# Two gated decoder layers on one core: the attention stage's staging transfers reordered over two queues, and the last stage's transposes moved from TensorE to DMA

## Chip, cores and metric

The kernel runs on one NeuronCore of one Trainium2 chip. The metric is the device time of one execution in microseconds (us); the time of a version is the median of its runs.

## Reference

The inputs are `x` and `ctx`, 128 batches of 128 rows by 256 columns in float32, a key mask, four gates and the weights of two layers.

```python
x = x + tanh(g_xattn[0]) * L0_xattn(LN(x), ctx, ctx, mask)   # 16 heads of 16, softmax attention over masked keys
x = x + tanh(g_ffn[0])   * L0_ffn(LN(x))                     # 8 experts, top 1, capacity 1.25, 256 -> 1024 -> 256
x = x + tanh(g_xattn[1]) * L1_xattn(LN(x), ctx, ctx)         # delays from a spectral correlation, values gathered
x = x + tanh(g_ffn[1])   * L1_ffn(LN(x))                     # below

h = gelu(LN(x) @ ternary(W_fc).T)                            # 256 -> 1024
y = layernorm(h, ln_w, ln_b) @ ternary(W_proj).T             # 1024 -> 256
```

`ternary` rounds a weight, divided by its mean magnitude, to -1, 0 or 1.

## The kernel before

All 128 batches stay in SBUF as `xres` in float32, and the stages run one after the other. Each stage is a block in which every engine has its own instruction stream and waits on semaphores; the order of work on each engine is written out by hand. Two stages are touched by the change.

**Attention stage (`cross_attention`).** The streams walk over slots `s`, one batch a slot, four slots in one turn of the loop (`slots`, L161). In slot `s`, TensorE computes the scores of batch `s+1` (`scores`, L481, whose matmuls are L491), the turned scores of batches `s-1` and `s` (`scores_turned`, L495, matmuls L505), the values and the turned inputs of later batches, the weighing with exponents (L546, L550), the projection of queries in even slots and of keys in odd slots for the batch pair that comes up two to three slots later (`project`, L566), and the output projection. VectorE takes the maxima of the scores (L722), the inputs' low parts (L743), the reciprocals (L760), the low parts of the projections (L772), the residual (L708) and two sets of row statistics. ScalarE takes the exponents (L647), copies from PSUM and the high parts of the projections (L681). GpSimd computes the two inverse deviations.

Queries and keys of a pair of batches go through DRAM, to be laid out by head. A projection (`stg`) is held as a bfloat16 high part, written by ScalarE in `project_high` (L676), and a bfloat16 low part, written by VectorE in `project_low` (L769). `write_stage` (L388), on SyncE's queue, waits for the low part (`sl`) and issues three writes of 128 KB to `stacked` (L392): the high part twice, the low part once. In every even slot `read_stacks` (L395) waits until all writes have landed, then issues four reads of 192 KB into `qst` and `kst` (L402) and one small read of mask rows into `kst` (L404). TensorE's `scores` waits for all five in the odd slot that follows (`stl`, L483). SyncE's queue also carries, in this order within a slot: the two small copies of the row maxima (`place_max`, L413, issues at L417), the reads of the pair, the loads of `x` and `ctx` and the clearing of `parts` (`load`, L420), a small copy over the mask rows (`drop_mask`, L408), and `write_stage`.

```python
            for s, r, j in slots(sp, n):
                if inside(s, n): place_max(Batch(r, j, 0))
                if r % 2 == 0 and inside(s + 2, n): read_stacks(s, Batch(r, j, 2))
                if inside(s + AHEAD_LOAD, n): load(Batch(r, j, AHEAD_LOAD))
                if inside(s + 1, n): drop_mask(Batch(r, j, 1))
                if inside(at.b, n): write_stage(s, which, at)
```

**Last stage (`ternary_ffn`).** The streams walk over 32 steps `q` of 512 rows (four batches). In a step the hidden layer is made in eight chunks `f` of 128 columns: `hidden` (TensorE, L1843), Gelu (ScalarE, L1923), high part (ScalarE, L1927), low part (VectorE, L2034), square (ScalarE, L1929), sums of pairs of chunks (VectorE, L2039, called `pair_rows`), and `back` (TensorE, L1855), three chunks behind. `half_sum` (L1874) adds the rows of two halves of a step for the layer norm after Gelu; the second half's call stands after chunk 1 of the next step and waits for the last `pair_rows`. The input of step `q+1` is normalised by VectorE (`normalise`, L2024, at chunk 0), turned by TensorE in two calls (`turn`, L1832, after chunks 2 and 4) through one PSUM bank, and split into a high part (ScalarE, `high`, L1915) and a low part (VectorE, `low_part`, L2030) at chunks 3 and 5, which give `xT`. Row statistics of step `q+2` come at chunk 5 (`stats`, L2011, L2017). GpSimd computes the deviations and adds the last term of the output (`finish`, L1973); SyncE stores 512 KB a step (L1999).

Of the kernel before, what the change touches and what calls it, by code (L numbers as in the profile page):

```python
# [8 lines left out]
BF16 = mybir.dt.bfloat16  # L9
# [6 lines left out]
P = 128  # L16
# [173 lines left out]
def cross_attention(nc, ctx, K):  # L190
# [172 lines left out]
    zeroed, wrote = sem("zeroed"), sem("stage_written")  # L363
# [7 lines left out]
    WRITES, READS, NEGS = 3, 5, 3  # L371
# [11 lines left out]

    with nc.Block() as block:

        @block.sync
        def _(sp):
            def write_stage(s, which, at):  # L388
                sp.wait_ge(sl, s + 5)
                for i, part in enumerate(((0, 0, 1), (0, 1, 0))[which]):  # L390
                    to = K.stacked[which, bass.ds(at.pair, 1), :, i * DH:(i + 1) * DH, :]
                    sp.dma_start(to.rearrange("o t d (b x) -> (o d b) t x", x=2 * PT),  # L392
                                 stg[:, part].rearrange("p m k -> p (m k)")).then_inc(wrote, 16)

            def read_stacks(s, at):  # L395
                sp.wait_ge(wrote, 16 * WRITES * (s + 4))
                if not first(at.pair, 2):
                    sp.wait_ge(stmm, 4 * at.pair - 4)
                for which, stack in enumerate((qst, kst)):
                    for tt in range(2):  # L400
# [3 lines left out]
                sp.dma_start(kst[ROWS:ROWS + 65:64, at.buf, :, :],  # L404
                             bass.AP(tensor=K.mask_rows.tensor, offset=at.pair * PT, ap=[[0, 2], [0, NB], [1, PT]])
                             ).then_inc(stl[at.buf], 16)
# [23 lines left out]
            for s, r, j in slots(sp, n):  # L430
# [3 lines left out]
                if r % 2 == 0 and inside(s + 2, n):  # L434
                    read_stacks(s, Batch(r, j, 2))
# [9 lines left out]
        def _(pool):  # L445
# [12 lines left out]
            def after(b):  # L458
# [6 lines left out]
                pool.tensor_tensor(rs2[:, :], ve2[:, :], K.half[:, :], ALU.pow).then_inc(rs2s, 1)  # L465
                pool.sem_inc(K.passed, 1)
                pool.tensor_copy(norm(b, 0), mv2[:, 0:1]).then_inc(ln2s, 1)
                pool.wait_ge(rs2s, b + 1)
                pool.sem_inc(K.passed, 1)
# [165 lines left out]
        def _(act):  # L635
# [39 lines left out]

            def project_high(s, which):  # L676
                act.wait_ge(pj, s + 5)
                if not first(s + 4, 1):
                    act.wait_ge(wrote, 16 * WRITES * (s + 4))
# [5 lines left out]
            for s, r, j in slots(act, n):  # L685
# [13 lines left out]
                if inside(at.b, n):  # L699
                    project_high(s, which)  # L700
                if inside(s + AHEAD_STATS, n):
                    normalise_in(s + AHEAD_STATS)

        @block.vector
        def _(dve):
# [63 lines left out]
            def project_low(s, which):  # L769
                dve.wait_ge(sh, s + 5)  # L770
                for m in range(DC):
# [1004 lines left out]
def ternary_ffn(nc, ctx, K):  # L1776
# [15 lines left out]
    def sem(name):  # L1792
# [6 lines left out]
    xh = sb("xh", [P, SC, D])  # L1799
    xT = sb("xT", [P, 2, 2, DC, G], BF16)  # L1800
# [10 lines left out]
    tbank, sbank, hb, yb = banks[0], banks[1], banks[2:4], banks[4:8]  # L1811
    (bns, mvs, ves, rss, xhs, tmm, th, tl, hmm, hfs, hqs, hh, hl, used, halves, s12s, sum_mm, m12s, msqs, vars_,
     ve2s, rs2s, cas, cbs, o1, o2, o3, stored, shares, hps, patterned) = (sem(x) for x in (
        "bn", "mv", "ve", "rs", "xhat", "t_mm", "t_high", "t_low", "h_mm", "h", "h_square", "h_high", "h_low",
# [8 lines left out]
    with nc.Block() as block:  # L1823

        @block.tensor
        def _(pe):
            def turn(q, c):
                pe.wait_ge(xhs, q + 1)
                if c or not first(q, 1):
                    pe.wait_ge(tl, DC * q + c)  # L1830
                for s in range(SC):
                    mm = pe.transpose(tbank[:, s * P:(s + 1) * P], xh[:, s, c * P:(c + 1) * P], K.ident[:, :])  # L1832
                mm.then_inc(tmm, 1)

            def hidden(q, p, f):
                if f == 0:
                    pe.wait_ge(tl, DC * (q + 1))
# [49 lines left out]
            turn(0, 0)  # L1887
            turn(0, 1)
            for q, p, h in steps(pe, nq):
                for f in range(FC):  # L1890
                    hidden(q, p, f)
# [10 lines left out]
                    if f in (2, 4) and not last(q, nq, 1):  # L1902
                        turn(q + 1, (f - 2) // 2)
# [6 lines left out]
        def _(act):  # L1910
            def high(q, p, c):
                act.wait_ge(tmm, DC * q + c + 1)
                if c == 0 and not first(q, 2):
                    act.wait_ge(hmm, (q - 1) * FC)
# [293 lines left out]
```

## Time and profile before

| | |
|---|---|
| Time of three runs | 3646.52, 3646.55, 3657.11 us; median 3646.55 us |
| Profiled execution | 3666.31 us; span from first to last instruction 3664.7 us |
| Attention stage in the span | about 35 to 1360 us |
| Last stage in the span | 3029 to 3665 us |
| TensorE busy over the span | 3061.6 us (84%) |
| VectorE busy | 2371.3 us (65%) |
| ScalarE busy | 1676.5 us (46%) |
| GpSimd busy | 1053.6 us (29%) |

The profile is of one execution. Engine names in rows: PE is TensorE's matmuls, PEld its weight loads, DVE VectorE, ACT ScalarE, POOL GpSimd, SP SyncE, and a q behind a name is that engine's sequencer (SPq issues DMAs). Matmuls overlap, so their busy times add up to more than the time they hold the engine. PEclk is the granted clock of TensorE as a share of 2.4 GHz; 0.5 is 1.2 GHz. An idle time in square brackets is that of the engine just ahead of the instruction, with what ended it.

### The profile page before, as it was taken

The numbers are of one execution on the slowest core, as the hardware profiler recorded it, in microseconds if no ns is written. First come the engines' busy times: TensorE is split into PE (matmuls) and PEld (weight loads), VectorE is DVE, ScalarE is ACT, GpSimd is POOL, SyncE is SP. The second block draws the span as 40 slices with busy tenths as digits, with TensorE's granted clock in tenths as the row PEclk, the third lists the DMA queues.
The fourth block names the chain that finished last, engine by engine and source line by source line (L and its number), as shares of the span: only waits on it lengthen the run. The fifth ranks groups of instructions, "written<-read, shape, count | busy, mean of one in ns | idle before, by whom it ended". The sixth has DMA issues, their size and how long they took to land. (4 is left out here: it accounts for less than half of the span.)

```text
span 3664.7 us, 91872 instructions
## 1 busy us (share of the span) xinstructions
PE 3061.6 (84%) x29146; PEld 2171.3 (59%) x29326; DVE 2371.3 (65%) x5252; ACT 1676.5 (46%) x3317; POOL 1053.6 (29%) x1862
## 2 busy tenths in 40 slices
PE   3888888888888880159999999997998898999998
PEld 2666666666666660036666666664665795565565
DVE  3888888888888878722222222225776337999997
ACT  1444545444544433522222222223554237888886
POOL 2222222212222215731101111005775802333333
PEclk8999999999999985579999999998999999999999
DMA  3444444444444423232223222112332550000001
GB/s 95 115 130 117 125 122 122 124 115 125 121 125 114 128 60 106 98 97 70 59 61 79 70 70 59 47 41 83 107 108 84 131 150 13 29 29 29 23 29 35
DMA packets 342489, 315.15 MB, mean 86 GB/s; under 512 B 127315, under 2 KB 317782, under 8 KB 342358
## 3 DMA queue, kind: packets, MB, share of 16 engines
q1 hardware_dynamic: 305142, 244.18, 25.2%
q0 software_dynamic: 16096, 48.25, 4.2%
q10 hardware_dynamic: 21120, 20.97, 1.8%
q8 instruction: 82, 1.34, 0.2%
q14 instruction: 49, 0.40, 0.0%
HBM read 164.73 MB, written 125.99 MB: 79 GB/s over the span
## 5 line engine op out<-in xcount | busy, mean ns | idle before, releaser
L1215 PE MATMUL d_hb<-d_tT,d_w 128*128 128x512 bf16 x1820 | 454.8, 385 | 145.1 <-DMA d_tT<-parts 107.9
L1273 DVE SCALAR_TENSOR_TENSOR d_hT<-d_hb,d_hT 128x512 bf16<-128x512 f32 x320 | 221.2, 691 | 543.9 <-ACT d_hT L1253 543.9
L1227 PE MATMUL d_yb<-d_w,d_hT 128*128 128x256 bf16 x3840 | 458.4, 273 | 0.0
L1253 ACT ACTIVATE d_hT<-d_hb 128x512 bf16<-128x512 f32 x320 | 191.0, 597 | 550.2 <-PE d_hb L1215 532.7
L1227 PEld LDWEIGHTS d_yb<-d_w,d_hT 128*128 128x128 bf16 x3840 | 375.7, 98 | 94.7
L1215 PEld LDWEIGHTS d_hb<-d_tT,d_w 128*128 128x128 bf16 x1920 | 186.6, 99 | 333.0 <-issue 135.4
L647 ACT ACTIVATE a_pT<-a_st,a_maddT 128x1024 f32<-128x1024 f32 x256 | 285.1, 1114 | 173.4 <-PE a_st L505 173.4
L722 DVE TENSOR_REDUCE a_negm<-a_s 128x8 f32<-128x1024 f32 x256 | 311.7, 1218 | 37.1 <-PE a_s L491 36.7
L1855 PE MATMUL h_bank<-h_wp,h_hT 128*128 128x256 bf16 x2048 | 265.1, 273 | 0.7 <-DVE h_hT L2034 0.7
L1843 PE MATMUL h_bank<-h_xT,h_wf 128*128 128x512 bf16 x945 | 249.6, 381 | 8.2 <-issue 2.9
L1855 PEld LDWEIGHTS h_bank<-h_wp,h_hT 128*128 128x128 bf16 x2048 | 200.3, 98 | 78.1 <-DVE h_hT L2034 1.0
L760 DVE RECIPROCAL a_coT<-a_pv 128x256 f32<-128x256 f32 x128 | 224.9, 1757 | 15.6 <-PE a_pv L550 14.6
L2034 DVE SCALAR_TENSOR_TENSOR h_hT<-h_hf,h_lnw,h_hT 128x512 bf16<-128x512 f32 x256 | 203.7, 805 | 37.8 <-ACT h_hT L1927 37.8
L674 ACT ACTIVATE a_tT<-a_f 128x256 f32<-128x256 f32 x128 | 49.0, 383 | 387.9 <-PE a_f L563 387.9
L461 POOL TENSOR_SCALAR a_ve<-a_mv 128x1 f32<-128x1 f32 x128 | 24.4, 190 | 653.9 <-DVE a_mv L717 653.9
L1409 POOL DMA_INDIRECT e_eo<-eout,e_at x128 | 128.3, 1002 | 264.4 <-DVE e_at L1496 229.5
L491 PE MATMUL a_s<-a_kst,a_qst 49*128 49x128 bf16 x2048 | 107.4, 227 | 106.0 <-DMA a_kst<-mask_rows 94.3
L1195 POOL CAST d_w<-d_staging 128x2048 bf16<-128x2048 f32 x14 | 26.4, 1884 | 582.1 <-PE d_yb L1227 538.2
L1927 ACT ACTIVATE h_hT<-h_hf,h_lnw 128x512 bf16<-128x512 f32 x256 | 184.8, 722 | 15.7 <-PE h_bank L1855 0.8
L505 PE MATMUL a_st<-a_qst,a_kst 51*128 51x128 bf16 x2048 | 109.5, 229 | 87.1 <-DMA a_qst<-a_nm 86.8
L1923 ACT ACTIVATE h_hf<-h_bank 128x512 f32<-128x512 f32 x256 | 150.2, 587 | 61.5 <-PE h_bank L1843 61.3
L546 PE MATMUL a_pv<-a_pT,a_vz 128*32 128x128 f32 x4096 | 172.0, 289 | 0.9 <-ACT a_pT L647 0.9
(292 smaller groups left out, 6625.9 us busy)
## 6 DMA issues: line engine op xcount, KB each, us to landing
stacked<-a_stg SPq DMA_DIRECT2D x384, 128.0 KB, 2.1
a_qst<-stacked SPq DMA_DIRECT2D x128, 192.0 KB
a_kst<-stacked SPq DMA_DIRECT2D x128, 192.0 KB
parts<-a_zeros SPq DMA_DIRECT2D x128, 160.0 KB, 2.5
eout<-d_ys ACTq DMA_DIRECT2D x40, 512.0 KB
xres<-x SPq DMA_DIRECT2D x128, 128.0 KB
a_cin<-ctx SPq DMA_DIRECT2D x128, 128.0 KB
e_cin<-ctx SPq DMA_DIRECT2D x128, 128.0 KB
```

Of the source, the lines that this page charges most:

```text
L546: pe.matmul(pvbank[32 * i:32 * i + 32, u * P:(u + 1) * P], vz[:, buf, h, :], pT[:, u, tt, i, :], start=tt == 0, stop=tt == 1)
L647: act.activation(pT[:, u].rearrange("p t i k -> p (t i k)"), stbank[:, :], ACT.Exp, bias=maddT[:, bass.ds(b, 1)]).then_inc(exps, 1)
L722: dve.tensor_reduce(negm[:, :, u * half:(u + 1) * half], sbank[:, :].rearrange("p (t i k) -> p t i k", t=2, i=half), AX.X, ALU.max, negate ...
L760: dve.reciprocal(coT[:, :], pvbank[:, D:2 * D]).then_inc(rds, 1)
L1215: mm = pe.matmul(bank[:, 0:G], w1[:, ep, wp, c * FF + f * P:c * FF + (f + 1) * P], tT[:, p, tp, c, :], start=k == 0, stop=k == 5)
L1227: mm = pe.matmul(yb[s][:, 0:D], hT[:, f % RING, hp, s * P:(s + 1) * P], w2[:, ep, wp, f * D:(f + 1) * D], start=f == 0 and hp == 0 and wp ...
L1253: act.activation(hT[:, f % RING, 0, :], hb[f % 2][:, 0:G], ACT.Relu).then_inc(hh, 1)
L1273: dve.scalar_tensor_tensor(hT[:, f % RING, 1, :], hb[f % 2][:, 0:G], 0.0, hT[:, f % RING, 0, :], ALU.max, ALU.subtract).then_inc(hl, 1)
L1843: mm = pe.matmul(hb[f % 2][:, :], wf[:, c, f * P:(f + 1) * P], xT[:, p, part, c, :], start=k == 0, stop=k == 3)
L1855: mm = pe.matmul(y_of(p, s), hT[:, f % RH, part, s * P:(s + 1) * P], wp[:, f, :], start=f == 0 and part == 0 and s % 2 == 0, stop=f == FC ...
L1927: act.activation(hT[:, f % RH, 0, :], hf[:, f, :], ACT.Copy, scale=lnw[:, f:f + 1]).then_inc(hh, 1)
L2034: dve.scalar_tensor_tensor(hT[:, f % RH, 1, :], hf[:, f, :], lnw[:, f:f + 1], hT[:, f % RH, 0, :], ALU.mult, ALU.subtract).then_inc(hl, 1)
```

## The change

In the attention stage:

- The high part's first copy is written from ScalarE's queue (`write_first`, behind `project_high` and ahead of `normalise_in`), its second copy from SyncE's queue as soon as the high part is there (`sh`), and the low part from SyncE's queue when `sl` comes. Each of the three has its own semaphore. `project_high` waits for the two high writes of the slot before, `project_low` for its low write.
- The mask rows' read is issued ahead of the four stack reads (`read_masks`), and before the wait for the writes.
- On GpSimd the copy of the second mean waits for the second deviation.

In the last stage:

- TensorE's `turn` goes. ScalarE and VectorE split the normalised rows in SBUF into `xp` (high and low, 1024 elements a row of 128 partitions, one instruction each); SyncE writes `xp` to `parts` in DRAM (`keep`, 512 KB) and reads it back with four transposing DMAs a step (`turn`), one step ahead.
- On VectorE `stats(q+2)` moves from chunk 5 to chunk 0, `normalise` is done for `q+2` at chunk 3, `low_part(q+2)` at chunk 5. On ScalarE `high(q+2)` and the store of step `q-2` stand at chunk 4. On GpSimd `deviation(q+2)` goes ahead of `deviation2(q-1)`.
- The store of the output moves from SyncE's queue to ScalarE's.

```diff
             def write_stage(s, which, at):
+                sp.wait_ge(sh, s + 5)
+                sp.sem_inc(K.passed, 1)
+                sp.dma_start(image(which, at, SECOND[which]), staged(0)).then_inc(wrote_second, 16)
                 sp.wait_ge(sl, s + 5)
-                for i, part in enumerate(((0, 0, 1), (0, 1, 0))[which]):
-                    to = K.stacked[which, bass.ds(at.pair, 1), :, i * DH:(i + 1) * DH, :]
-                    sp.dma_start(to.rearrange("o t d (b x) -> (o d b) t x", x=2 * PT),
-                                 stg[:, part].rearrange("p m k -> p (m k)")).then_inc(wrote, 16)
+                sp.sem_inc(K.passed, 1)
+                sp.dma_start(image(which, at, LOW[which]), staged(1)).then_inc(wrote_low, 16)
+
+            def read_masks(at):
                 if not first(at.pair, 2):
                     sp.wait_ge(stmm, 4 * at.pair - 4)
+                    sp.sem_inc(K.passed, 1)
+                sp.dma_start(kst[ROWS:ROWS + 65:64, at.buf, :, :], ...).then_inc(stl[at.buf], 16)
+            def read_stacks(s, at):
+                sp.wait_ge(wrote_first, 16 * (s + 4))
+                sp.wait_ge(wrote_second, 16 * (s + 4))
+                sp.wait_ge(wrote_low, 16 * (s + 4))
                 ...                                    # the four reads
-                sp.dma_start(kst[ROWS:ROWS + 65:64, at.buf, :, :], ...).then_inc(stl[at.buf], 16)
...
                 if r % 2 == 0 and inside(s + 2, n):
+                    read_masks(Batch(r, j, 2))
                     read_stacks(s, Batch(r, j, 2))
...
+            def write_first(s, which, at):
+                act.wait_ge(sh, s + 5)
+                act.dma_start(image(which, at, 0), staged(0)).then_inc(wrote_first, 16)
...
                     project_high(s, which)
+                    write_first(s, which, at)
...
@@ ternary_ffn, TensorE @@
-            def turn(q, c):
-                pe.wait_ge(xhs, q + 1)
-                if c or not first(q, 1):
-                    pe.wait_ge(tl, DC * q + c)
-                for s in range(SC):
-                    mm = pe.transpose(tbank[:, s * P:(s + 1) * P], xh[:, s, c * P:(c + 1) * P], K.ident[:, :])
-                mm.then_inc(tmm, 1)
-                    pe.wait_ge(tl, DC * (q + 1))
+                    pe.wait_ge(turned[p], 64 * (h + 1))
@@ ScalarE @@
+            def high(q):
+                act.wait_ge(xhs, q + 1)
+                if not first(q, 1):
+                    act.wait_ge(kept, 16 * q)
+                act.activation(xp[:, :, 0, :], xh[:, :, :], ACT.Copy).then_inc(th, 1)
+            def store(q):
+                act.wait_ge(o3, SC * q + SC)
+                act.dma_start(outv[bass.ds(q, 1)].rearrange("a p s d -> p (a s) d"), osb[:, :, :]
+                              ).then_inc(stored, 16)
-                    if f in (3, 5) and not last(q, nq, 1):
-                        high(q + 1, 1 - p, (f - 3) // 2)
+                    if f == 4 and not last(q, nq, 2):
+                        high(q + 2)
+                    if f == 4 and not first(q, 2):
+                        store(q - 2)
                     chunk(q, f)
@@ SyncE @@
+            def keep(q):                               # waits th, tl
+                sp.dma_start(K.parts[bass.ds(q * G, G), :].rearrange("(s p) d -> p s d", p=P),
+                             xp[:, :, :, :].rearrange("p s a d -> p s (a d)")).then_inc(kept, 16)
+            def turn(q, p):                            # waits kept, and hmm of step q-2
+                for part in range(2):
+                    for c in range(DC):
+                        at = part * D + c * P
+                        sp.dma_start(xT[:, p, part, c, :], K.parts[bass.ds(q * G, G), at:at + P], transpose=True
+                                     ).then_inc(turned[p], 16)
+            keep(0)
+            turn(0, 0)
+            keep(1)
+            for q, p, h in steps(sp, nq):
+                if not last(q, nq, 1):
+                    turn(q + 1, 1 - p)
+                if not last(q, nq, 2):
+                    keep(q + 2)
@@ VectorE @@
+            def low_part(q):
+                dve.tensor_tensor(xp[:, :, 1, :], xh[:, :, :], xp[:, :, 0, :], ALU.subtract).then_inc(tl, 1)
-                    if f == 0 and not last(q, nq, 1):
-                        normalise(q + 1)
+                    if f == 0 and not last(q, nq, 2):
+                        stats(q + 2)
+                    if f == 3 and not last(q, nq, 2):
+                        normalise(q + 2)
                     if f == 4 and not first(q, 1):
                         moments(q - 1)
-                    if f in (3, 5) and not last(q, nq, 1):
-                        low_part(q + 1, 1 - p, (f - 3) // 2)
                     if f == 5 and not last(q, nq, 2):
-                        stats(q + 2)
+                        low_part(q + 2)
```

## Rows read from the trace of the kernel before

**Rows 1.** Windows, slots: length, busy PE PEld DVE ACT POOL, PEclk, DMA share, GB/s.

```profile
700.68:709.67 8.99, 7.53 (x122) 5.88 (x116) 8.18 (x17) 4.78 (x8) 2.15 (x7) 1.00 0.54 137
709.67:720.81 11.14, 9.33 (x130) 7.31 (x130) 8.31 (x17) 5.30 (x10) 2.06 (x7) 0.85 0.35 110
720.81:730.32 9.51, 7.89 (x130) 6.30 (x130) 8.37 (x18) 4.58 (x9) 2.12 (x7) 1.00 0.53 132
...
188.50:198.15 9.65, 7.95 (x130) 6.29 (x130) 8.23 (x17) 5.07 (x10) 2.06 (x7) 1.00 0.42 126
```

**Rows 2.** Line L708, one instruction a slot: first and last start.

```profile
L708 DVE SCALAR_TENSOR_TENSOR xres<-a_o,gates,xres x119: 472/474/484, 125.8 to 1320.2; 128x256 f32 x115, 128x256 f32<-128x256 f32 x4
```

**Rows 3.** Waits, 100 to 1300 us: us in total, times, longest.

```profile
PE a_s L491 <- DMA a_kst<-mask_rows: 85.3, 58, 2.7
DVE a_xT L743 <- ACT a_xT L660: 81.8, 59, 1.8
PE a_st L505 <- DMA a_qst<-a_nm: 79.8, 67, 1.9
```

**Rows 4.** Timeline of SyncE's queue in an even slot: start, us, issues.

```profile
700.95 2.12 SPq L392 DMA_DIRECT2D stacked<-a_stg  x3
703.18 1.44 SPq L417 DMA_DIRECT2D a_qst<-a_nm  x2
704.88 0.87 SPq L402 DMA_DIRECT2D a_qst<-stacked  x2
705.85 0.87 SPq L402 DMA_DIRECT2D a_kst<-stacked  x2
706.93 0.59 SPq L404 DMA_DIRECT2D a_kst<-mask_rows  x1
```

**Rows 5.** Timeline, TensorE at the start of two odd slots.

```profile
189.61 0.40 PE L491 MATMUL a_s<-a_kst,a_qst 49*128 49x128 bf16 x8 [1.12 <-DMA a_kst<-mask_rows]
...
710.90 0.47 PE L491 MATMUL a_s<-a_kst,a_qst 49*128 49x128 bf16 x8 [1.23 <-DMA a_kst<-mask_rows]
```

**Rows 6.** Timeline, ScalarE behind its last activation of an even slot.

```profile
709.78 0.27 ACT L640 ACTIVATE a_nm<-a_f 32x128 bf16<-32x128 f32 x1 [0.45 <-PE a_f L603]
```

**Rows 7.** Expert stage, 1550 to 2350 us: transposing DMAs, min/median/max ns of an issue.

```profile
L1174 SPq DMA_TRANSPOSE d_tT<-parts x144: 1122/1178/2206, 1584.9 to 2347.0; - x144
```

**Rows 8.** DMA issues of the last stage: count, KB, us to landing.

```profile
out<-h_osb SPq DMA_DIRECT2D x32, 512.0 KB, 2.9
```

**Rows 9.** Timeline of VectorE, one step of the last stage.

```profile
3343.26 1.22 DVE L2039 TENSOR_TENSOR h_hf<-h_hf 128x512 f32<-128x512 f32 x1
...
3345.97 2.20 DVE L2024 TENSOR_SCALAR h_xh<-xres,h_mv,h_rs 128x256 f32 x4
...
3353.72 0.75 DVE L2034 SCALAR_TENSOR_TENSOR h_hT<-h_hf,h_lnw,h_hT 128x512 bf16<-128x512 f32 x1 [0.62 <-ACT h_hT L1927]
3354.72 0.69 DVE L2030 TENSOR_TENSOR h_xT<-h_bank,h_xT 128x512 bf16<-128x512 f32 x1 [0.25 <-ACT h_xT L1915]
3355.33 1.39 DVE L2011 BATCH_NORM_STATS2 h_st<-xres 128x6 f32 x4
3356.64 0.41 DVE L2017 BATCH_NORM_AGGREGATE h_mv<-h_st 128x2 f32<-128x6 f32 x4
...
3362.34 1.22 DVE L2039 TENSOR_TENSOR h_hf<-h_hf 128x512 f32<-128x512 f32 x1
```

**Rows 10.** Timeline of ScalarE at chunk 4 of the same step.

```profile
3352.33 0.60 ACT L1923 ACTIVATE h_hf<-h_bank 128x512 f32<-128x512 f32 x1 [0.67 <-PE h_bank L1843]
3352.96 0.72 ACT L1927 ACTIVATE h_hT<-h_hf,h_lnw 128x512 bf16<-128x512 f32 x1
```

**Rows 11.** Line L1772, VectorE beside GpSimd: min/median/max ns.

```profile
L1772 DVE SCALAR_TENSOR_TENSOR xres<-g_bank,gates,xres x128: 482/484/485, 2861.8 to 3027.7; 128x256 f32 x124, 128x256 f32<-128x256 f32 x4
```

**Rows 12.** Timeline, start of the last stage.

```profile
3032.56 1.38 DVE L2024 TENSOR_SCALAR h_xh<-xres,h_mv,h_rs 128x256 f32<-128x256 f32 x4 [1.43 <-POOL h_rs L1959]
...
3039.58 1.91 PE L1843 MATMUL h_bank<-h_xT,h_wf 128*128 128x512 bf16 x4 [1.81 <-DVE h_xT L2030]
```

More of the change, by code:

```diff
@@ L382, in projection, with image, staged @@
         return which, Batch(r, j, 4 - which)
+    SECOND, LOW = (1, 2), (2, 1)
+    def image(which, at, i):
+        return K.stacked[which, bass.ds(at.pair, 1), :, i * DH:(i + 1) * DH, :].rearrange(
+            "o t d (b x) -> (o d b) t x", x=2 * PT)
+    def staged(part):
+        return stg[:, part].rearrange("p m k -> p (m k)")
     with nc.Block() as block:
@@ L770, in project_low @@
                 dve.wait_ge(sh, s + 5)
+                if not first(s + 4, 1):
+                    dve.wait_ge(wrote_low, 16 * (s + 4))
                 for m in range(DC):
@@ L1826, in _, with hidden @@
         def _(pe):
[L1827 to L1835 removed]
+            def hidden(q, p, h, f):
                 if f == 0:
[L1837 removed]
+                    pe.wait_ge(turned[p], 64 * (h + 1))
                 if f >= 2 or not first(q, 1):
@@ L1886, in _ @@
             pe.wait_ge(shares, 10)
-            turn(0, 0)
-            turn(0, 1)
             for q, p, h in steps(pe, nq):
                 for f in range(FC):
-                    hidden(q, p, f)
+                    hidden(q, p, h, f)
                     if f >= LAG:
@@ L1901, in _ @@
                         half_sum(q, 0)
-                    if f in (2, 4) and not last(q, nq, 1):
-                        turn(q + 1, (f - 2) // 2)
             for f in range(FC - LAG, FC):
@@ L1910, in _ @@
         def _(act):
[L1911 to L1914, printed above, removed]
-                act.activation(xT[:, p, 0, c, :], tbank[:, :], ACT.Copy).then_inc(th, 1)
+            def high(q):
[7 more added lines that the diff above has]
+                              ).then_inc(stored, 16)
             def chunk(q, f):
@@ L1945, in _ @@
                         sum_out(q - 1)
+            store(nq - 2)
             sum_out(nq - 1)
+            store(nq - 1)
+            act.wait_ge(stored, 16 * nq)
         @block.gpsimd
@@ L1985, in _ @@
             for q, p, h in steps(pool, nq):
-                if not first(q, 1):
-                    deviation2(q - 1)
                 if not last(q, nq, 2):
@@ L2026, in normalise @@
                 ins.then_inc(xhs, 1)
-            def low_part(q, p, c):
-                dve.wait_ge(th, DC * q + c + 1)
-                dve.tensor_tensor(xT[:, p, 1, c, :], tbank[:, :], xT[:, p, 0, c, :], ALU.subtract).then_inc(tl, 1)
+            def low_part(q):
+                dve.wait_ge(th, q + 1)
+                if not first(q, 1):
+                    dve.wait_ge(kept, 16 * q)
+                dve.tensor_tensor(xp[:, :, 1, :], xh[:, :, :], xp[:, :, 0, :], ALU.subtract).then_inc(tl, 1)
             def chunk(q, f):
```

56 lines of the change are left out of this document (33 added, 23 removed).

## The prediction

> **What bounds the kernel now.** I read the page first, for the stretches in which an engine is full, then for each of the two changed stages the waits, the windows and the timelines.
>
> In the attention stage VectorE sets the pace. A slot begins with its residual (L708); 118 slots take 125.8 to 1320.2 us, so a pair of slots takes 20.24 us [rows 2]. An even slot is 8.99 or 9.51 us long and VectorE is busy for 8.2 to 8.4 us of it; the odd slot between them took 11.14 us with the same busy time of 8.31 us [rows 1]. So about 2 us of each pair are a hole in an odd slot. With even slots at (8.99 + 9.51) / 2 = 9.25 us, the mean odd slot is 20.24 - 9.25 = 10.99 us.
>
> The waits name the hole: TensorE stands at the scores (L491) for the last read of a pair, 85.3 us in 58 times, 1.47 us each, and VectorE then waits for the inputs' high part 59 times [rows 3]. It has two parts. TensorE starts 1.23 us after the slot's beginning (709.67) in one case and 1.11 us after it (188.50) in the other [rows 1, 5], nearly the same; but the first slot is 11.14 us long at a mean clock of 0.85 and the second 9.65 us at 1.00. So 1.49 - 0.12 = 1.37 us is TensorE at 1.2 GHz behind the stall, and only the rest is the stall. Ahead of that fall TensorE had stood twice within a slot: at the turned scores (L505) for the small copies of the maxima, 79.8 us in 67 times, and at L491 [rows 3].
>
> Why the reads are late is SyncE's queue in the even slot. When the low part is there it issues three writes (2.12 us), then the maxima's copies (1.44), then at 704.88 the four reads and at 706.93 the mask rows [rows 4]; TensorE is released at 710.90 [rows 5]. The queue is behind by its own issue time.
>
> In the last stage two engines close a loop. From the end of a step's last pair sum on VectorE (3343.26 + 1.22 = 3344.48) to that of the next (3363.56) is 19.08 us [rows 9]. On the way TensorE adds the second half and makes chunks 2 to 4, ScalarE makes Gelu 4, and VectorE takes chunk 4's low part at 3353.72, for which it waited 0.62 us; ScalarE had waited 0.67 us for TensorE [rows 9, 10].
>
> **The change, part by part: attention.** After `sl` one write is left of three: 2 / 3 of 2.12 = 1.41 us of issue leave the path. The mask rows' issue goes in ahead of the reads: 0.59 us and some 0.1 for its waits. The reads thus start 0.7 us earlier, at about 704.2. The low part's write, issued at 700.95, must have landed by then; in the kernel before the third of the writes began at about 702.4 and the reads, which wait for it, at 704.88, so 2.5 us do, and 703.5 is in time. The mask rows no longer come last: they were issued 1.1 us behind the last pair of reads; I count 0.2 us for their small transfer. Together 0.9 us; from below 0.7 (the mask rows' landing was free), from above 1.4 (their issue turns out to be covered).
>
> TensorE then starts 1.4 (mean, from the mean stall beside the two rows) - 0.9 = 0.5 us behind the slot's beginning. Along the full-clock row, 9.65 - (1.11 - 0.5) = 9.04 us for the odd slot; the shortest slot shown is 8.99. I take 9.3, between this and 9.65, since transfers on a second queue now run beside the reads. The fall of the clock I count as gone: the slot with a stall of 1.12 us kept 1.00, and the stall at L505 ahead of it shrinks, as the copies of the maxima are issued 1.41 us earlier and it was 79.8 / 67 = 1.19 us. That stall itself I cost at nothing: VectorE's full even slot hides it. Without that cover it would be a gain of up to 1.2 us a pair. A pair becomes 9.25 + 9.3 = 18.55 us, 1.69 less; times 59 pairs, 100 us.
>
> At nothing go: the issue on ScalarE, at 2.12 / 3 = 0.7 us, behind `project_high`. ScalarE idles 0.45 us ahead of its next activation [rows 6]; the 0.25 us that reach it are followed by a wait for TensorE. Behind it are queued the normalisation six slots ahead and then the maxima's copy out, which SyncE and TensorE wait for. If the cover is gone it costs 0.25 us a slot, 30 us. The early second write is issued while SyncE would wait for the low part. The new waits of ScalarE and VectorE are for writes one slot old. GpSimd's reordered copy is read a slot later.
>
> The Trainium skill, "DMA: Bandwidth & Descriptors", section on issuing engines, says that transfers from all engines run on the same 16 DMA engines and interleave, and that issuing from several saves only issue time. By the first half the change would give little (a rival below); the rows show that issue time is what makes the reads late, and by it the sum is the one above.
>
> **The last stage.** The loop's first part was 3353.72 - 3344.48 = 9.24 us. Now chunk 4 on ScalarE stands behind `high`, which waits for the normalisation at VectorE's chunk 3. From the pair sum's end: output rows 1.49 (to 3345.97), statistics 1.72 (3355.33 to 3357.05), three chunks' low parts and a pair sum about 2.6 (they are about half of the 4.93 us from 3348.17 to 3353.10), normalisation 1.38 without GpSimd beside it [rows 9, 12]: 7.2. Then `high` of 1024 elements as twice 0.60, the store's issue 0.6, Gelu 0.60 and high part 0.72 [rows 10], some gaps: 10.4 us. The second part, 9.84 us, loses a low part with its wait (3354.47 to 3355.33, 0.86 us) and the statistics (1.64 us start to start), and gains a low part of 1024 as 1.2 us; 8.5, or 8.2 if the later wait for ScalarE goes too. The step becomes 18.6 to 18.9, I take 18.7: 0.38 less, times 31 steps 12 us. TensorE loses eight transposes a step, but it is not what closes the loop, so they count for nothing.
>
> The statistics now stand where GpSimd adds output rows. There the four normalisations took 2.20 us, against 1.38 free [rows 9, 12]; if statistics suffer as much, the step is 19.5. An instruction with one SBUF input beside GpSimd's additions took 482 to 485 ns throughout [rows 11], so I take no slowdown, and keep 19.5 as the bound. The Trainium skill, "SBUF — State Buffer", section on who interferes with whom, says that VectorE contends with GpSimd only with two SBUF inputs or in a two-port mode; by it the statistics stay at 1.72.
>
> The start costs. Before, 3033.94 to 3039.58, 5.6 us from the normalisation to the first hidden chunk [rows 12]. Now two parts of 1.2, a write of 512 KB landing after 2.9 [rows 8], four transposing issues of 1.18, the last landing some 2.9 us after its issue [rows 7, 8], and 0.5 of waits: 12.2 us, so 7 more (5 to 10). Later transposes run a step ahead, 7 us of 18, hidden. The store now comes at chunk 4 and lands 2.9 us later, ahead of the output rows at chunk 6; without that cover each us late costs 31 us. The stage: -12 + 7 = -5 us (-15 to +20).
>
> **Sum.** -100 - 5 = -105 us on the execution's own 3666.3 gives 3561; that execution is 19.8 us above the median of the runs, 3646.55, which goes to 3541 us.
>
> **Rivals.**
> 1. The clock still falls. TensorE still stands about a us at L491. Against it speaks the slot at 1.00, for it that 11.14 us slots have hardly a longer stall. Then the odd slot loses 0.9 us alone: 59 x 0.9 = 53, and 5: 3588.
> 2. The reads gain little: ScalarE's 128 KB interleave with the reads of the same slot, or the reads wait for the low write. The reads leave 0.2 us earlier: 12 + 5: 3630. The queue's order in rows 4 speaks against.
> 3. Slower: ScalarE's write, issued in the even slot while the reads are in flight, takes their bandwidth. From 0.9 us of delay the gain is gone; at 1.3 us the odd slot grows by 0.4, 24 us less the 5: 3666. For it speaks a DMA share of 0.54 in even slots [rows 1].
> 4. More: odd slots reach 8.99 and even ones lose 0.25 (VectorE's wait for the staged high part): 59 x 2.5 = 148, and 10: 3490.
> 5. Statistics slow beside GpSimd: a step of 19.5, +13 and +7: 3566 with the rest as forecast; inside the range.
>
> **How the numbers follow.** Forecast with rival 5 inside 0.56 (3515 to 3570), rival 1 0.17, rival 2 0.10, rival 3 0.07, rival 4 0.08, and 0.02 for no change. Leaving out rivals 2 to 4 on each side gives 3500 to 3600. A measurement here can tell 0.3% (11 us) from no change; faster 0.91, same 0.02, slower 0.07.
>
> **What would show it.** Right: TensorE's wait at L491 under 0.6 us a pair and released by a stack read, no wait of that size at L505, PEclk 1.00 through the stage, odd slots of 9.0 to 9.5 us; in the last stage no wait for transposes after the first, ScalarE waiting for VectorE's normalisation, steps of 18.5 to 18.9 us. Wrong: odd slots over 10 us, clock 0.85 in them, reads starting later than 704.5 on the scale of rows 4, ScalarE late at its copy of the maxima, or a step of over 19.1 us.

## Result and the profile after

The changed kernel takes 3634.58 us (median of 11 runs, 3628.72 to 3638.04) against 3649.89 us for the kernel before (11 runs, 3643.69 to 3663.84): a ratio of 0.995, 95% interval 0.9938 to 0.9961. It is faster, by half a per cent; 3541 us, with a range of 3500 to 3600, had been forecast. The profiled execution took 3631.95 us.

**Attention stage after.** Windows of an odd and an even slot, twice, in the columns of [rows 1]:

```profile
677.25:686.31 9.06, 8.06 (x130) 6.29 (x130) 8.32 (x18) 5.17 (x11) 2.10 (x7) 1.00 0.53 134
686.31:697.76 11.45, 9.72 (x146) 7.74 (x146) 8.36 (x17) 4.82 (x8) 2.04 (x7) 0.85 0.39 109
697.76:706.49 8.73, 7.44 (x120) 5.85 (x114) 8.14 (x18) 5.35 (x11) 2.12 (x7) 1.00 0.56 143
706.49:717.76 11.27, 9.39 (x132) 7.49 (x132) 8.37 (x17) 4.86 (x9) 2.04 (x7) 0.85 0.36 107
```

The even slots lost 0.26 and 0.45 us (8.73 and 9.06 for 8.99 and 9.51), and these odd ones kept their length and their mean clock of 0.85. Over the whole stretch from 120 to 1160 us, slot by slot, the mean granted clock lies under 0.93 in 44 of 52 odd slots, against 36 of 52 in the kernel before; an odd slot with such a fall is 11.43 us long on the mean (11.36 before), one without it 9.95 us (9.89 before). Within the last of these odd slots (three windows, the same columns):

```profile
706.49:708.49 2.00, 0.76 (x18) 0.65 (x19) 1.40 (x5) 0.07 (x1) 0.31 (x2) 1.00 1.08 291
708.50:711.91 3.41, 3.41 (x42) 2.77 (x44) 2.02 (x4) 2.07 (x3) 0.72 (x3) 0.50 0.20 58
711.92:717.76 5.84, 5.21 (x82) 4.05 (x74) 4.92 (x10) 2.73 (x5) 1.00 (x3) 1.00 0.21 72
```

TensorE had started again at 707.73, after 1.64 us at the scores. In the middle one it works without a pause, at a granted clock of 0.50, which is 1.2 GHz; on both sides of it the clock is 1.00, 2.4 GHz. The residual of the changed kernel, one instruction a slot, stretch of 113 slots:

```profile
L734 DVE SCALAR_TENSOR_TENSOR xres<-a_o,gates,xres x113: 472/476/477, 122.5 to 1249.0; 128x256 f32 x113
```

That is 1126.5 / 112 x 2 = 20.12 us a pair, where 18.55 had been forecast; the same count gives 20.25 us in the kernel before. The waits of this stage after, 100 to 1300 us (total, times, longest):

```profile
ACT a_xhat L688 <- issue: 119.7, 116, 1.1
PE a_s L511 <- DMA a_kst<-stacked: 108.0, 60, 2.3
...
DVE a_xT L769 <- ACT a_xT L680: 77.3, 60, 1.8
...
PEld a_st L525 <- DMA a_qst<-a_nm: 0.2, 1, 0.2
```

Beside [rows 3]: the wait for the maxima's copies is gone (79.8 us to 0.2), but the wait for the stacks grew, from 1.47 to 108.0 / 60 = 1.80 us a pair. It now ends with the last stack read. SyncE's queue in the even slot that begins at 697.76:

```profile
698.10 0.57 SPq L405 DMA_DIRECT2D stacked<-a_stg  x1
698.91 1.43 SPq L437 DMA_DIRECT2D a_qst<-a_nm  x2
700.69 0.58 SPq L411 DMA_DIRECT2D a_kst<-mask_rows  x1
701.75 0.90 SPq L425 DMA_DIRECT2D a_qst<-stacked  x2
702.84 0.81 SPq L425 DMA_DIRECT2D a_kst<-stacked  x2
```

The maxima's copies start 0.81 us after the low part's write, and end 2.58 us behind the slot's beginning; before they ended 3.94 us behind it [rows 4]. But the reads start 3.99 us behind it, against 4.20 before: 1.41 us lie between the copies' end and the first read, where 0.26 us lay.

**Last stage after.** One copy of the sums a step, first and last start, in the kernel before and in the changed one: 590.6 / 31 = 19.05 us and 557.1 / 31 = 17.97 us a step.

```profile
L1935 ACT ACTIVATE h_s<-h_bank x32: 597/597/598, 3060.2 to 3650.8; 128x512 f32<-128x512 f32 x32
L1958 ACT ACTIVATE h_s<-h_bank x32: 576/597/597, 3059.3 to 3616.4; 128x512 f32<-128x512 f32 x32
```

VectorE over most of a step, beside [rows 9]:

```profile
3307.00 1.22 DVE L2091 TENSOR_TENSOR h_hf<-h_hf 128x512 f32<-128x512 f32 x1
...
3309.72 1.39 DVE L2061 BATCH_NORM_STATS2 h_st<-xres 128x6 f32 x4
...
3313.98 1.38 DVE L2074 TENSOR_SCALAR h_xh<-xres,h_mv,h_rs 128x256 f32 x4
...
3317.80 0.75 DVE L2086 SCALAR_TENSOR_TENSOR h_hT<-h_hf,h_lnw,h_hT 128x512 bf16<-128x512 f32 x1 [0.71 <-ACT h_hT L1950]
```

And ScalarE at chunk 4, beside [rows 10]:

```profile
3315.47 1.06 ACT L1933 ACTIVATE h_xp<-h_xh 128x1024 bf16<-128x1024 f32 x1 [0.57 <-DVE h_xh L2074]
3315.69 0.38 ACTq L1937 DMA_DIRECT2D out<-h_osb  x1
3316.44 0.58 ACT L1946 ACTIVATE h_hf<-h_bank 128x512 f32<-128x512 f32 x1
3317.05 0.72 ACT L1950 ACTIVATE h_hT<-h_hf,h_lnw 128x512 bf16<-128x512 f32 x1
```

The store is issued while the activation ahead of it still runs, and Gelu follows with no idle time. TensorE's groups from 3100 to 3600 us (busy, mean ns, idle ahead), first the kernel before:

```profile
L1843 PE MATMUL h_bank<-h_xT,h_wf 128*128 128x512 bf16 x773 | 203.6, 379 | 5.1 <-issue 2.1
...
L1874 PE MATMUL h_bank<-h_hf,h_pick 128*32 128x512 f32 x208 | 54.7, 605 | 6.3 <-DVE h_hf L2039 6.3
L1832 PE MATMUL h_bank<-ident,h_xh 128*128 128x128 f32 x212 | 33.3, 280 | 0.0
```

And the changed kernel, same view and stretch:

```profile
L1865 PE MATMUL h_bank<-h_xT,h_wf 128*128 128x512 bf16 x893 | 229.9, 380 | 0.0
...
L1896 PE MATMUL h_bank<-h_hf,h_pick 128*32 128x512 f32 x224 | 58.9, 605 | 2.8 <-DVE h_hf L2091 0.2
```

In 500 us, TensorE stood idle for 5.1 + 6.3 = 11.4 us before, 0.44 us of a step of 19.05, and for 2.8 us after, 0.1 us a step. The busy times of the transposes that left add up to 33.3 / 212 x 8 = 1.26 us a step, but they overlap with their neighbours': the time in which the engine is busy at all goes from 488.55 to 497.16 of these 500 us, which is 18.61 us of a step before and 17.87 after, 0.74 less. The stage's start, after:

```profile
3025.24 1.38 DVE L2074 TENSOR_SCALAR h_xh<-xres,h_mv,h_rs 128x256 f32<-128x256 f32 x4 [1.43 <-POOL h_rs L1987]
...
3038.84 1.44 PE L1865 MATMUL h_bank<-h_xT,h_wf 128*128 128x512 bf16 x3 [15.85 <-DMA h_xT<-parts]
```

From the end of the normalisation to the first hidden chunk 12.2 us pass, 6.6 more than in [rows 12].

### The profile page after: what moved, and what is told of

It is laid out like the page before. It is cut to its first block and busy times, and to the rows that moved or that the text cites. A ratio compares the mean times of both kernels' runs of the same rounds, so it can differ in the third digit from the quotient of the medians.

```text
span 3630.2 us, 92454 instructions
## 1 busy us (share of the span) xinstructions
PE 3057.5 (84%) x29070; PEld 2159.2 (59%) x29070; DVE 2343.6 (65%) x5220; ACT 1682.3 (46%) x3285; POOL 1051.9 (29%) x1862
## 5 line engine op out<-in xcount | busy, mean ns | idle before, releaser
L1243 PE MATMUL d_hb<-d_tT,d_w 128*128 128x512 bf16 x1920 | 467.6, 384 | 141.4 <-DMA d_tT<-parts 107.7
L1865 PE MATMUL h_bank<-h_xT,h_wf 128*128 128x512 bf16 x1024 | 265.1, 382 | 15.9 <-DMA h_xT<-parts 15.9
L566 PE MATMUL a_pv<-a_pT,a_vz 128*32 128x128 f32 x4096 | 189.0, 310 | 0.6 <-ACT a_pT L667 0.6
L2001 POOL TENSOR_TENSOR h_osb<-h_osb,h_gu 128x256 f32<-128x256 f32 x128 | 116.9, 933 | 215.6 <-DVE h_osb L2120 215.6
L1865 PEld LDWEIGHTS h_bank<-h_xT,h_wf 128*128 128x128 bf16 x1024 | 95.6, 101 | 135.4 <-issue 46.5
```

What stands on the lines that cost most here:

```text
L566: pe.matmul(pvbank[32 * i:32 * i + 32, u * P:(u + 1) * P], vz[:, buf, h, :], pT[:, u, tt, i, :], start=tt == 0, stop=tt == 1)
L1243: mm = pe.matmul(bank[:, 0:G], w1[:, ep, wp, c * FF + f * P:c * FF + (f + 1) * P], tT[:, p, tp, c, :], start=k == 0, stop=k == 5)
L1865: mm = pe.matmul(hb[f % 2][:, :], wf[:, c, f * P:(f + 1) * P], xT[:, p, part, c, :], start=k == 0, stop=k == 3)
```

## Experiments

Each ratio is to the kernel before, run on the same chip beside it; the pair of slots is worked out as above, from 113 residuals of the profiled execution.

| Kernel | Ratio | 95% interval | Pair, us |
|---|---|---|---|
| before | 1 | | 20.25 |
| changed | 0.995 | 0.9938 to 0.9961 | 20.12 |
| e1, attention part alone | 1.0036 | 1.0023 to 1.0049 | 20.17 |
| e2, last stage alone | 0.992 | 0.9892 to 0.9948 | 20.00 |
| e3, changed, extra TensorE work | 0.9787 | 0.9771 to 0.9803 | 19.19 |
| e4, changed, query stacks first | 0.9803 | 0.9786 to 0.9819 | 19.20 |
| e5, changed, mask rows last | 0.9756 | 0.9732 to 0.9781 | 18.81 |
| e6, changed, all writes on SyncE | 0.9946 | 0.9926 to 0.9966 | 19.99 |
| e7, before, extra TensorE work | 0.9964 | 0.9947 to 0.9982 | 19.68 |
| e8, query stacks first, extra work | 1.0001 | 0.9984 to 1.0018 | 20.39 |
| e9, mask rows last, extra work | 0.9634 | 0.9599 to 0.9669 | 18.32 |
| e10, mask rows last, writes on SyncE | 0.9748 | 0.9714 to 0.9783 | 19.11 |
| e11, changed, transposes' work put back | 1.002 | 1.0005 to 1.0035 | |

**e1 and e2: each half of the change alone.** One function of the kernel before is replaced by the changed one.

```diff
 # e1
-def cross_attention(nc, ctx, K):   # before
+def cross_attention(nc, ctx, K):   # changed
 # e2
-def ternary_ffn(nc, ctx, K):   # before
+def ternary_ffn(nc, ctx, K):   # changed
```

> The kernel before with the attention stage's part of the change alone. Theory A (the attention part gains little because a pair of slots is a loop from the low part to the reads, their landing, TensorE's restart and the next low part, of which only 0.33 us went): 5 to 12 us faster, ratio 0.997 to 0.999. Rival (the two parts disturb each other, and the attention part alone is worth what was forecast): 60 us or more.

> The kernel before with the last stage's part of the change alone. Theory (the loop of a step is 1.1 us shorter, and the start 6.6 us longer): the last stage 27 us shorter, 15 to 27 us in the timed runs. Rival (the profile of before was slow there, and the part is worth the 5 us of the prediction): 0 to 8 us.

Measured: 3656.87 and 3618.87 us, where the kernel before took 3643.76. The attention part costs 13 us, the last stage brings 25. By the ratios that is +0.36% and -0.8%, together -0.44%, near the whole change's -0.5%. Theory A of e1 had expected a small gain, its rival a large one; a small loss came out, outside both. e2 has the old attention code, and its pair is 20.00 us: the same code takes 20.25 us in one execution and 20.00 in another, so the 0.13 us between the pairs of before and after in the table show no gain. The clock fell in 36 of 52 odd slots in the one and in 29 of 52 in the other; the execution from which the prediction started was one with a long attention stage.

**e3: the clock.** Eight matmuls of 512 columns are put ahead of TensorE's wait for the stacks, so that it doesn't stand there.

```diff
-                if u == 0:
-                    pe.wait_ge(stl[at.buf], 16 * READS * (at.quad + 1))
                 if not first(at.b, 1) or u:
                     pe.wait_ge(maxs, 2 * at.b + u)
+                if u == 0 and at.half == 0 and not first(at.b, 1):
+                    for _ in range(8):
+                        pe.matmul(sbank[:, 0:512], identb[:, :], wq[:, 0].rearrange("p c d -> p (c d)"), start=True, stop=True)
+                if u == 0:
+                    pe.wait_ge(stl[at.buf], 16 * READS * (at.quad + 1))
```

> The changed kernel; ahead of the wait for the stacks TensorE does eight extra matmuls of 512 columns into the score bank, 1.7 us at full clock, whose results are overwritten. Theory B (the clock falls because TensorE stands still there, and the fall costs 1.3 us in 45 of 52 odd slots): no fall of the clock in odd slots, pairs of 18.8 us in place of 20.1, 60 to 75 us faster than the changed kernel (about 3565). Rival (the fall has another cause, or the stall alone counts): pairs stay at 20 us.

Measured: 3569.74 us, 65 us less than the changed kernel. Work that nobody needs takes 0.93 us off a pair (1.3 had been expected), and the clock falls in none of the 54 odd slots from 120 to 1160 us. The fall of the clock behind the stall is a loss of its own.

**e4: the reads.** The query stacks, whose writes are a slot older, are read at the head of the even slot; only the key stacks stay behind the mask rows.

```diff
+                if r % 2 == 0 and inside(s + 2, n):
+                    read_stack(s, Batch(r, j, 2), 0)
                 if inside(s, n):
                     place_max(Batch(r, j, 0))
                 if r % 2 == 0 and inside(s + 2, n):
                     read_masks(Batch(r, j, 2))
-                    read_stacks(s, Batch(r, j, 2))
+                    read_stack(s, Batch(r, j, 2), 1)
```

> The changed kernel with the two reads of the query stack at the head of the even slot, ahead of the maxima's copies and of the wait for the keys' low part; the mask rows and the key stack's two reads stay where they were. Theory A (the reads' landing closes the loop): the last landing 1.5 to 2 us earlier behind the low part, pairs 1.3 us or more shorter, 75 us or more with the clock's falls that go; the turned scores wait 1 us for the maxima's copies in even slots, hidden. Rival (the loop is closed elsewhere, by VectorE or the maxima's copies): less than 20 us.

Measured: 3573.78 us, 0.92 us a pair, less than theory A's 1.3 and far more than its rival's. When the stacks land does set the odd slot. But the stall did not vanish, it moved: TensorE now waits in the even slot for the maxima's copies, which stand behind the query reads.

```profile
PE a_st L527 <- DMA a_qst<-a_nm: 104.7, 62, 2.7
```

**e5: the place of one small issue.** The mask rows go behind the four reads, as in the kernel before; the reads also take over the mask rows' wait for the old scores, which the excerpt leaves out. All the rest of the change stays.

```diff
                 if r % 2 == 0 and inside(s + 2, n):
-                    read_masks(Batch(r, j, 2))
                     read_stacks(s, Batch(r, j, 2))
+                    read_masks(Batch(r, j, 2))
```

> The changed kernel with the mask rows issued behind the four stack reads of a pair instead of ahead of them (its wait for the old scores moves to the reads). Loop theory (a pair of slots is closed by low part -> writes' issue -> reads -> landing -> TensorE): the reads start 0.6 to 0.7 us earlier, the mask rows land at most 0.1 us behind them, TensorE stands at the scores about 1.2 instead of 1.8 us, a pair is 0.6 us shorter, 30 to 45 us in all, more if the clock falls less often: ratio 0.980 to 0.987. Rival (the last transfer's landing counts, whichever it is, and the mask rows are the last again): the stall stays at 1.7 to 1.8 us and the ratio at 0.993 to 0.997.

Measured: 3549.22 us, 0.9756; better than the expectation's 0.980. SyncE's queue in the even slot that begins at 690.85:

```profile
691.30 0.57 SPq L405 DMA_DIRECT2D stacked<-a_stg  x1
692.00 1.44 SPq L440 DMA_DIRECT2D a_qst<-a_nm  x2
694.08 0.86 SPq L428 DMA_DIRECT2D a_qst<-stacked  x2
695.13 0.81 SPq L428 DMA_DIRECT2D a_kst<-stacked  x2
696.19 0.60 SPq L411 DMA_DIRECT2D a_kst<-mask_rows  x1
```

The reads start 3.23 us behind the slot's beginning, 0.76 earlier than in the changed kernel, and the wait for the stacks falls to 64.9 / 61 = 1.06 us, though the mask rows end it:

```profile
PE a_s L514 <- DMA a_kst<-mask_rows: 64.9, 61, 2.7
```

The windows show why a pair gains 1.3 us from reads that come 0.8 us earlier:

```profile
682.04:690.85 8.81, 8.37 (x146) 6.75 (x146) 8.21 (x18) 4.57 (x8) 2.13 (x7) 1.00 0.32 108
690.85:699.57 8.72, 7.43 (x120) 5.86 (x114) 8.13 (x17) 5.36 (x11) 2.12 (x7) 1.00 0.66 154
699.57:710.41 10.84, 9.35 (x132) 7.37 (x133) 8.30 (x18) 4.89 (x9) 2.13 (x7) 0.84 0.32 104
710.41:719.46 9.05, 8.06 (x130) 6.29 (x130) 8.31 (x18) 5.17 (x11) 2.10 (x7) 1.00 0.61 153
719.46:728.43 8.97, 8.32 (x146) 6.75 (x146) 8.30 (x17) 4.72 (x9) 2.13 (x7) 1.00 0.38 125
```

Two of these three odd slots keep the full clock and are 8.8 to 9.0 us long; the third still falls to 0.84. From 120 to 1160 us the clock falls in 25 of 55 odd slots, where it fell in 44 of 52, and the 30 at full clock are 9.19 us long on the mean, 0.76 shorter than in the changed kernel. So the earlier reads give about 0.76 us, as much as they come earlier, and the falls that go give most of the rest. The prediction's full-clock sum was 9.04 us, and it took 9.3.

**e6: the second issuing engine.** The first write goes back to SyncE, still ahead of the low part.

```diff
                 sp.wait_ge(sh, s + 5)
                 sp.sem_inc(K.passed, 1)
+                sp.dma_start(image(which, at, 0), staged(0)).then_inc(wrote_first, 16)
                 sp.dma_start(image(which, at, SECOND[which]), staged(0)).then_inc(wrote_second, 16)
...
                     project_high(s, which)
-                    write_first(s, which, at)
```

> The changed kernel with the first write of the high part issued on SyncE again, ahead of the second, both while the low part is still being made; all the rest as changed. If the second issuing engine is what matters: two issues of 0.6 us do not fit wholly in the wait for the low part, the reads start 0.1 to 0.4 us later, ratio 0.996 to 1.002. Rival: ScalarE's issue waits about 1 us for its own result and holds up the normalisation and the maxima's copy behind it; without it those come 0.5 us earlier and the ratio is 0.988 to 0.994.

Measured: 0.9946, the changed kernel's 0.995 within the interval. The ratio lies between the two readings, and its interval reaches into both, so neither is borne out: no help or harm of ScalarE's issue can be told in time while the stall is there.

**e7: the clock alone, on the kernel before.** The edit of e3, nothing of the change.

> The kernel before, with eight extra matmuls of 512 columns (into a bank that nobody reads then) on TensorE ahead of its wait for the stack reads, once a pair; nothing of the change. If the fall of the clock is most of the hole in the old attention stage: the falls (36 of 51 pairs, about 1.3 us each) go, 45 to 60 us, ratio 0.983 to 0.988. If the hole is the queue alone, and the fall only fills it: 0.996 to 1.002.

Measured: 0.9964, at the edge of the second reading. All slots near 700 us are at full clock, and the odd ones are still long:

```profile
696.20:706.51 10.31, 9.57 (x138) 6.91 (x138) 8.23 (x17) 5.08 (x10) 2.06 (x7) 1.00 0.44 122
706.51:716.01 9.50, 7.93 (x131) 6.39 (x132) 8.37 (x17) 4.58 (x9) 2.13 (x7) 1.00 0.51 135
```

Without the fall the old odd slot is 10.3 us with this extra work. In the kernel before, the 16 odd slots that kept the clock are 9.89 us long on the mean (the prediction had read 9.65 from one of them), and the 36 others 11.36: a fall costs 1.47 us there, and the extra work itself costs a full-clock slot some 0.45 us. So the queue and the fall were both part of the hole, and the edit gives back only part of what the fall took. The same edit brings 0.93 us a pair in e3, and 0.57 here (0.32 against the 20.00 of e2, which has the same attention code).

**e8 and e9: which two go together.** e8 is e4 with the mask rows last and six extra matmuls; e9 is e5 with four.

```diff
 # e9, as e3 on top of e5
+                    for _ in range(4):
+                        pe.matmul(sbank[:, 0:512], ...)
```

> The changed kernel with the query stacks read at the head of the even slot, the key stacks ahead of the mask rows, and six extra matmuls of 512 columns ahead of TensorE's wait. If either of the two alone takes the whole hole out (each gave 61 to 65 us), VectorE's full slots of about 9 us are the floor and both together give nothing more: ratio 0.976 to 0.981. Rival: they are independent losses and add up: ratio 0.962 to 0.970.

> The changed kernel with the mask rows behind the reads, and four extra matmuls of 512 columns on TensorE ahead of its wait for the stack reads, once a pair (they fill the 1.0 us that it still stands there). If the fall of the clock still costs in that kernel: pairs go from 18.83 to 18.3 to 18.6 us, 15 to 30 us, ratio 0.967 to 0.972. Rival (with the stall down to 1.0 us the falls cost little, and the extra work only delays TensorE): 0.974 to 0.980.

Measured: e8 1.0001, no gain left, which neither reading allowed; e9 0.9634, the fastest of all, 3511.5 us, and better than its first reading (0.967). In e8 TensorE waits for the maxima's copies for 99.5 us in 58 times, now in the even slot, and its extra work stands in an odd slot that shows no wait of its matmuls for the stacks. At full clock both slots are near 9.9 us; and the clock falls in 17 of 51 even slots, which are then 11.6 us long on the mean. One of these:

```profile
713.44:725.98 12.54, 10.44 (x131) 7.78 (x132) 8.45 (x18) 4.79 (x9) 2.10 (x7) 0.78 0.48 141
```

In e9 the copies keep their place ahead of the reads, and the clock falls in none of 57 odd slots (in 4 even ones):

```profile
689.70:699.08 9.38, 8.42 (x133) 6.38 (x132) 8.23 (x18) 4.97 (x10) 2.12 (x7) 1.00 0.43 136
699.08:708.12 9.04, 8.53 (x133) 6.62 (x134) 8.30 (x17) 4.86 (x10) 2.10 (x7) 1.00 0.61 131
```

**e10: e5 without the second engine.** The edit of e6 on e5.

> The changed kernel with the mask rows behind the reads, and with all three writes on SyncE (the two of the high part while the low part is made); ScalarE issues none. If the early issue of the high part's writes is what counts and not the second engine: the reads start within 0.15 us of where they do with ScalarE's issue, pairs of 18.7 to 18.9 us, ratio 0.972 to 0.978. If the second engine is needed: the reads 0.3 us or more later, pairs of over 19.2 us, ratio over 0.982.

Measured: 0.9748 against e5's 0.9756. The two can't be told apart in time, as the first reading had it. In the profiled executions the reads start 3.41 us behind the end of the low part against 3.33 in e5 (means over the pairs from 120 to 1160 us), 0.08 later and within the expectation's 0.15; the pair is 0.3 us longer, 19.11, more than the expected 18.9. The second engine is not needed for the gain. That the early issue of the high part's writes brings it is what is left, and it is not tested by itself.

**e11: TensorE's work in the last stage.**

```diff
                     if f == 5:
                         half_sum(q, 0)
+                    if f in (2, 4):
+                        for i in range(4):
+                            pe.transpose(tbank[:, i * P:(i + 1) * P], K.ident[:, :], K.ident[:, :])
```

> The changed kernel with eight extra transposes a step of the last stage on TensorE (of a constant, into a bank that nobody reads), four behind chunk 2 and four behind chunk 4, as many as the change took away: 8 times 0.16 us. If TensorE's own work has become the length of a step (17.8 of 17.98 us): steps of 19.0 to 19.3 us, 30 to 40 us in all, ratio 1.003 to 1.006. If the chain through VectorE and ScalarE is the length, as the prediction had it: steps of 18.0 to 18.3 us, ratio 0.995 to 0.998.

Measured: 1.002, 25 us more than the changed kernel's ratio would give (0.007 of 3644). The copy of the sums again, first and last start:

```profile
L1961 ACT ACTIVATE h_s<-h_bank x32: 597/597/597, 3060.2 to 3642.2; 128x512 f32<-128x512 f32 x32
```

The extra transposes among TensorE's groups, 3100 to 3600 us:

```profile
L1924 PE MATMUL h_bank<-ident 128*128 128x128 f32 x212 | 31.8, 273 | 0.0
```

A step is 582.0 / 31 = 18.77 us, 0.80 longer: between the two readings, nearer to the first. From 3100 to 3600 us TensorE is now busy for 499.52 of the 500 us, 18.75 us of a step, 0.88 more than in the changed kernel. ScalarE's waits for the hidden chunks come back too: 50.3 us in 78 times before, 12.4 in 30 in the changed kernel, 39.4 in 74 here. Of the 1.08 us that the change takes off a step, 0.8 come back with the transposes' work alone.

## Why the prediction was wrong, step by step

**The attention part: the step that failed is "the reads thus start 0.7 us earlier".** The times here are means over the 52 pairs from 120 to 1160 us of each trace, counted from the end of the low part. The maxima's copies end at 4.09 us before and 2.62 after, 1.47 us earlier, where the issue time taken off the path had been put at 1.41; right. From there to the first read 0.33 us pass before and 1.44 after: the mask rows' issue and the new waits around it cost 1.11 us, and had been put at 0.7. The mask rows' own issue is 0.58 us; the rest is the time between issues, about 0.35 us ahead of it and 0.5 behind it. So the reads start 0.36 us earlier (4.06 for 4.42), not 0.7. The term for the mask rows no longer landing last, put at 0.2, came to 0.07 (from first read to TensorE 6.18 us before, 6.11 after). TensorE is released 0.43 us earlier in place of 0.9. e5 removes the mis-sized term alone, and brings 0.9756.

**The even slot was held constant, and that failed too.** With the copies of the maxima earlier, the stall at the turned scores went as forecast; but it had been costed at nothing, "VectorE's full even slot hides it", with up to 1.2 us of gain if it does not. With that stall gone the even slots became 0.26 and 0.45 us shorter in turn, 8.89 us on the mean for 9.31 (in e4, where the copies are late again, those near 700 us are 9.4 us and longer). These 0.42 us take up the 0.43 us by which TensorE is released earlier: it starts 1.37 us behind the odd slot's beginning in both kernels, where 0.5 had been forecast. The odd slot stayed as long as it was, with a fall of the clock or without one, and TensorE, which is ready earlier, stands longer at the scores: 1.80 us a pair for 1.47.

**The clock.** "The fall of the clock I count as gone" followed from a short stall; with a longer one it came more often, in 44 of 52 odd slots for 36 (46 in e1, 29 in e2 with the old code). Its price had the right size: 1.37 us by the prediction, 1.47 by the odd slots of the kernel before. Against the kernel before that is 8 more falls in 52 pairs, some 12 us, against some 22 us from the shorter even slots; against e2 it is 15 more, some 22 us, against some 18. So the falls took back half of what the even slots gave, or all of it and more, by the execution that one compares with. The timed runs point the same way: averaged over the whole execution the granted clock was 0.924 to 0.929 in the six runs of e1, against 0.933 to 0.940 in the nine runs of the kernel before beside them. What makes up the whole of e1's 13 us is not shown, nor why one execution of the same code has 36 falls and another 29. Even with the stall at 1.06 us (e5) the fall stays in 25 of 55 odd slots; it goes from all of them when the rest is filled (e9). Rival 1, the fall that stays, had been given 0.17. Rival 2 came nearest in time (3630), with the reads 0.2 us earlier; but its reason was not what the runs show. It blamed the transfers of the writes, and these held up nothing: in e5 the reads start 2.78 us behind the issue of the low write, in the changed kernel 701.75 - 698.10 = 3.65 us.

**The second engine.** Its cost was put at nothing, and that held in time (e6, e10), though ScalarE's idle time at the issue is 1.03 us a slot, where 0.25 us had been counted as reaching it. The copies of the maxima end 2.64 us behind the low part with it (e5) and 2.75 without it (e10): 0.11 us of issue time are what it saves. The cited rule of the Trainium skill, "DMA: Bandwidth & Descriptors", section on issuing engines, that only issue time is saved, agrees with these traces. The step missed on what was put back into the same queue.

**The last stage: "TensorE loses eight transposes a step, but it is not what closes the loop, so they count for nothing" failed.** TensorE stood idle for 0.44 us a step of 19.05 before. A loop through VectorE and ScalarE in which each waits now and then for TensorE had been taken for the bound; ScalarE's waits for TensorE's chunks, of which [rows 10] has one, fell by 37.9 us in 500 with the change, and e11 brings 27.0 of these back: they were mostly TensorE's fullness. With the transposes' work put back the step falls by only 0.28 us, near the 0.38 of the forecast, though not for its reason, as TensorE is then busy all the time. The chain's own terms, beside that: VectorE's part up to the end of the normalisation 7.14 us (7.2 forecast), `high` 1.06 (1.2 forecast), the store's issue nothing (0.6 forecast), since it ran beside the activation; so the first part is 9.58 us (10.4 forecast) and the second 8.38 (8.2 to 8.5 forecast). The store's term is thus the other one that was mis-sized. The step fell by 1.08 us instead of 0.38, 31 times 33 us; the start cost 6.6 (7 forecast). The stage brought 27 us in the profiled executions, not 5.

**Statistics beside GpSimd** took 1.39 us for four (3309.72, with GpSimd's addition from 3309.47 on for 1.59 us), the same as in [rows 9], so rival 5 is out. The rule of "SBUF — State Buffer" in the Trainium skill, section on who interferes with whom, agrees with this: an instruction of VectorE with one SBUF input, outside the two-port modes, does not contend with GpSimd.

So there are two errors of opposite sign: the attention part +13 us (e1) instead of -100, the last stage -25 (e2) instead of -5.

## What to carry to other kernels

Count what a reordering puts ahead of the critical transfer as carefully as what it takes away: issue, waits and the gaps between them, from the queue's own rows; one small issue moved by one place was worth 2% here. When a stall and a lower clock come together, measure them apart by filling the stall with useless matmuls, and count what these cost by themselves (e7); and shortening the work ahead of a stall lengthens the stall unless its releaser moves by more. Where a slot ends on a transfer, follow both ends of the wait: what releases the engine, and when the engine gets there. Before a removed instruction is costed at nothing, add up its engine's idle time in that stage: an engine that is idle for 2% of a step can be the bound, as TensorE was here, even if the chain of waits names others.

## What the runs showed of the hardware that was not expected

A DMA issue on ScalarE costs very different times. In the attention stage, where it waits for the activation just ahead of it, the next activation starts after 119.7 / 116 = 1.03 us of idle time; in the last stage, where what it waits for is long done, it runs beside the activation ahead of it (0.38 us from 3315.69 on, within an activation that lasts until 3316.53) and no idle time is seen.

TensorE's granted clock fell behind stalls that were 1.06 us on average in e5, in 25 of 55 odd slots, and not in the others. With the stalls filled by 4 matmuls it fell in none of 57, and a pair went from 18.81 to 18.32 us. Why some stalls are followed by a fall and others not was not settled.
